# Gated cross-attention kernel: three pairs of VectorE operations in the attention loop each become one, and the values are projected in 128 columns a half

### Which function is being tuned?

```python
# x [64,128,128], ctx [64,77,128]; 16 heads of 8; keys 77 (64 "main" + 13 "rest")
q = split(layernorm(x) @ wq + bq);  k = split(ctx @ wk + bk);  v = split(ctx @ wv + bv)
logits = einsum('bhqd,bhkd->bhqk', q, k) / sqrt(8) + (1 - mask) * -1e9
attn = softmax(logits) * group_prob
x = x + tanh(g_xattn) * (einsum('bhqk,bhkd->bhqd', attn, v) @ wo + bo)
# then a second layernorm, and 32 experts of 64 with the best 4 gated in, per token
x = x + tanh(g_ffn) * experts(layernorm(x))
```

### What does the change do?

The maxima of quads 2 and 3 are one reduction over two banks, and their shifts one addition over two banks. The value weights and their bias are laid out with zeros between the heads, so that either half of the value projection is 128 columns wide, with zeros where the other half's heads stand; the value addition then covers all 128 partitions in one operation of 128 columns in place of two of 64 partitions x 64 columns. The weight tile grows from 832 to 1024 columns.

```diff
-VCOLS = HALF * DH
+VCOLS = 2 * HALF * DH
@@ VectorE, step(t)
+                logits_of = lambda r: ps[:, bank_lg[r]:bank_lg[r] + 2, 0:4 * KEYS].rearrange("p r (h k) -> p r h k", k=KEYS)
...
-                    for r in range(2, 4):
-                        dve.wait_ge(lg_done[r], t + 1)
-                        dve.tensor_reduce(negmax[:, p, 4 * r:4 * r + 4],
-                                          heads_of(ps[:, bank_lg[r], 0:4 * KEYS]),
-                                          AX.X, ALU.max, negate=True).then_inc(max_ready[2], 1)
+                    dve.wait_ge(lg_done[2], t + 1)
+                    dve.wait_ge(lg_done[3], t + 1)
+                    dve.tensor_reduce(negmax[:, p, HALF:H].rearrange("p (r h) -> p r h", r=2), logits_of(2),
+                                      AX.X, ALU.max, negate=True).then_inc(max_ready[2], 1)
...
-                    dve.wait_ge(max_ready[2], (t + 1) * 2)
+                    dve.wait_ge(max_ready[2], t + 1)
...
-                    for r in range(2, 4):
-                        v = dve.tensor_tensor(heads_of(soft[:, p, 4 * r * KEYS:4 * (r + 1) * KEYS]),
-                                              heads_of(ps[:, bank_lg[r], 0:4 * KEYS]),
-                                              negmax[:, p, 4 * r:4 * r + 4, None].broadcast_to([P, 4, KEYS]), ALU.add)
+                    v = dve.tensor_tensor(soft[:, p, HALF * KEYS:H * KEYS].rearrange("p (r h k) -> p r h k", r=2, k=KEYS), logits_of(2),
+                                          negmax[:, p, HALF:H].rearrange("p (r h) -> p r h", r=2)[:, :, :, None].broadcast_to([P, 2, 4, KEYS]), ALU.add)
...
-                    spots = lambda v: v.rearrange("p (g h d) -> p g h d", h=2, d=DH)
-                    for e in range(2):
-                        rows = slice(KMAIN * e, KMAIN * e + KMAIN)
-                        v = dve.tensor_tensor(free_dims(vmain[rows, q, DH * e:DH * e + 1], (2 * STRIP, HALF // 2), (STRIP + 2 * DH, 2), (1, DH)),
-                                              spots(ps[rows, bank_v, 0:VCOLS]), spots(bv_main[rows, :]), ALU.add)
+                    spots = lambda v: v.rearrange("p (g h d) -> p g h d", h=2, d=2 * DH)
+                    v = dve.tensor_tensor(free_dims(vmain[:, q, 0:1], (2 * STRIP, HALF // 2), (STRIP + 2 * DH, 2), (1, 2 * DH)),
+                                          spots(ps[:, bank_v, 0:VCOLS]), spots(bv_main), ALU.add)
@@ host: layout of the weights
-    wv_even_odd = np.concatenate([wv_heads[:, e::2].reshape(D, VCOLS) for e in range(2)], axis=1)
-    bv_even_odd = np.concatenate([np.tile(bv_heads[:, e::2].reshape(1, VCOLS), (KMAIN, 1)) for e in range(2)])
+    wv_even_odd = np.zeros((D, 2, HALF, 2, DH), np.float32)
+    bv_even_odd = np.zeros((2, HALF, 2, DH), np.float32)
+    for e in range(2):
+        wv_even_odd[:, e, :, e] = wv_heads[:, e::2]
+        bv_even_odd[e, :, e] = bv_heads[0, e::2]
```

More of the change, by code:

```diff
@@ L1550 @@
                   column("L0_xattn_wk_b"), rows("g_xattn"), rows("g_ffn"), headmask]
-    attn_cols = [wv_even_odd, bv_even_odd,
+    attn_cols = [wv_even_odd.reshape(D, 2 * VCOLS), np.repeat(bv_even_odd.reshape(2, VCOLS), KMAIN, axis=0),
                  inputs["L0_xattn_wv_k"], inputs["L0_xattn_wo_k"], remmask, rows("L0_xattn_wv_b"), rows("L0_xattn_wo_b")]
```

### Where does the old version spend its time?

How to read it: one execution, slowest core, us unless ns; L and a number is a source line. 1 busy time by engine, 2 the same in 40 slices (tenths; PEclk the granted TensorE clock), 3 DMA queues, 4 the chain that set the end, 5 groups by cost and what they waited for, 6 DMA issues and landing times.

```text
span 716.6 us, 21699 instructions
## 1 busy us (share of the span) xinstructions
PE 680.6 (95%) x5988; PEld 429.4 (60%) x5988; DVE 602.6 (84%) x1612; ACT 530.2 (74%) x1832; POOL 590.4 (82%) x844
## 2 busy tenths in 40 slices
PE   5898999999999999899899999999999999999997
PEld 4676777777777777677644444444444444444443
DVE  7999999999999999999888889777667776667753
ACT  5799999999999999999655656555565555555543
POOL 2668998988998989889778888888788887888885
PEclk9799999999999999999999999999999999999999
DMA  9422222222222222247309888898788898878983
GB/s 347 148 65 60 70 63 70 63 67 67 72 68 70 68 66 70 59 132 186 80 5 231 194 189 198 206 231 220 184 198 200 212 231 189 201 198 195 244 204 82
DMA packets 69706, 102.19 MB, mean 143 GB/s; under 512 B 16896, under 2 KB 52096, under 8 KB 69120
## 3 DMA queue, kind: packets, MB, share of 16 engines
q1 hardware_dynamic: 68624, 96.99, 54.6%
q10 hardware_dynamic: 1008, 4.30, 1.5%
HBM read 96.01 MB, written 5.24 MB: 141 GB/s over the span
## 4 chain that ended last, share of the span: by engine, by line
PE 56%; DVE 19%; ACT 12%; issue 8%; DMA 2%; DVEq 1%; SPq 1%; POOL 0%; POOLq 0%; ACTq 0%
PE ps L574 8%; PE ps L575 8%; PE ps L576 8%; PE ps L590 7%; PE ps L592 7%; PE ps L591 7%; ACT soft L675 7%; DVE negmax L979 3%; DVE soft L998 2%; ACT xn L688 2%; DVE negmax L962 2%; DVE sums L954 2%; DVE wT L986 2%; PE ps L458 2%; DMA ctxT<-in_ctx 2%
## 5 line engine op out<-in xcount | busy, mean ns | idle before, releaser
L1354 POOL TENSOR_TENSOR hid_lo<-hid,hid_hi 128x512 f16<-128x512 f32 x256 | 292.8, 1159 | 60.7 <-ACT hid_hi L774 48.7
L774 ACT CAST hid_hi<-hid 128x512 f16<-128x512 f32 x256 | 156.6, 617 | 152.2 <-DVE hid L1137 152.0
L1137 DVE SCALAR_TENSOR_TENSOR hid<-ps,gates_wide 128x512 f32<-128x512 f32 x256 | 176.1, 688 | 90.9 <-PE ps L576 67.0
L675 ACT ACTIVATE soft<-ps,negmax 128x77 f32<-128x77 f32 x512 | 167.2, 411 | 11.8 <-DVE negmax L962 11.0
L675 ACT ACTIVATION_READ_ACCUMULATOR soft<-ps,negmax 128x1 f32 x512 | 131.7, 292 | 0.0
L1301 POOL TENSOR_TENSOR wmain<-soft,prob_g 128x512 f32<-128x512 f32 x64 | 76.0, 1188 | 31.6 <-ACT soft L675 29.6
L574 PE MATMUL ps<-x_hi,keys_hi 128*128 128x512 f16 x256 | 97.5, 381 | 0.9 <-DVE x_all L974 0.9
L575 PE MATMUL ps<-x_lo,keys_hi 128*128 128x512 f16 x256 | 97.5, 381 | 0.0
L576 PE MATMUL ps<-x_hi,keys_lo 128*128 128x512 f16 x256 | 97.3, 380 | 0.0
L590 PE MATMUL ps<-hid_hi,values_hi 128*128 128x512 f16 x256 | 97.0, 379 | 0.2 <-POOL hid_lo L1354 0.2
L592 PE MATMUL ps<-hid_lo,values_hi 128*128 128x512 f16 x256 | 97.0, 379 | 0.0
(11 more groups left out here) (203 smaller groups left out, 1496.6 us busy)
## 6 DMA issues: line engine op xcount, KB each, us to landing
gates_wide<-gates_dram SPq DMA_DIRECT2D x256, 256.0 KB, 7.3
mask_in<-in_mask SPq DMA_DIRECT2D x64, 128.0 KB, 2.1
ctxT<-in_ctx SPq DMA_DIRECT2D x64, 102.5 KB, 2.0
probT<-in_fsideT SPq DMA_DIRECT2D x64, 64.0 KB, 2.0
out<-keys_raw SPq DMA_DIRECT2D x16, 256.0 KB, 8.0
prob_g<-in_fside SPq DMA_DIRECT2D x64, 38.5 KB, 1.8
x_all<-in_x SPq DMA_DIRECT2D x1, 1280.0 KB, 16.1
keys_raw<-in_keys ACTq DMA_DIRECT2D x1, 1024.0 KB, 10.2
```

The costliest lines, as they stand in the source:

```text
L675: v = act.activation(soft[:, p, h * KEYS:(h + 1) * KEYS], ps[:, bank_lg[r], (h - 4 * r) * KEYS:(h - 4 * r + 1) * KEYS], ACT.Exp, bias=negm ...
L774: act.copy(hid_hi[:, f % RING, :], hid[:, f % LAG, :]).then_inc(hhi_ready, 1)
L1137: dve.scalar_tensor_tensor(hid[:, f % LAG, :], ps[:, bank_u[f % UP], :], 0.0, gates_wide[:, f, :], ALU.max, ALU.mult).then_inc(hid_ready, 1)
L1354: pool.tensor_tensor(hid_lo[:, f % RING, :], hid[:, f % LAG, :], hid_hi[:, f % RING, :], ALU.subtract).then_inc(hlo_ready, 1)
```

### What were the times without the change?

| | us |
|---|---|
| median of 3 runs (lowest to highest) | 718.13 (717.42 to 718.81) |
| time of the profiled execution | 718.77 |
| its span | 716.6 |
| busy over the span: TensorE, VectorE, ScalarE, GpSimd | 680.6, 602.6, 530.2, 590.4 |
| from one L954 (first VectorE operation of a step) to the next, 62 to 78 us and 89 to 140 us | 5.18 |
| the same, 202 to 207 us (202.04 to 207.13) | 5.09 |
| the same, 270 to 286 us (270.37, 275.54, 281.03, 286.39) | 5.17, 5.49, 5.36 |
| VectorE idle before L954, at 207.13 us, ended by ScalarE's L720 | 0.17 |
| chain of waits at 190 to 206 us | ScalarE's operations and issue time alone |

### Did it help?

Change in run time: -1.2%.

| | before | after |
|---|---|---|
| median (lowest to highest), us | 717.9 (717.42 to 718.81) | 709.1 (708.69 to 709.9) |
| ratio to before, 95% interval | 1 | 0.9884 (0.9871 to 0.9896) |
| time of the profiled execution, its span | 718.77, 716.6 | 709.9, 708.1 |

The account below looks back on a forecast made before the run. VectorE was taken to set most steps, ScalarE some, with TensorE's floor about 5.0 us after. Gains of 3, 1.6, 0, 1.2 and 1 us made about 6.8 us, cut to 5 us for waits: 713.0 us, range 708.5 to 717.5.

Parts of the forecast that it names:

- VectorE's saving a step: VectorE in each attention step: 0.07 us off the maxima, 0.07 off the shifts, 0.2 off the value additions, some 0.34 us.
- TensorE's cost: Value products twice as wide on TensorE: 0.05 to 0.15 us more, as the halves may overlap; its only long wait is 0.22 us.
- The way to the other side: Wider value products not overlapped delay the logits 0.17 us in 64 steps: about 722 us; slower by over 0.2%, chance 0.08.
- Steps 8 to 27: Attention steps set by VectorE: from 5.18 to about 5.03 us each, 3 us gained in all.
- TensorE's floor: Step length that TensorE alone would allow: about 4.9 us before the change and 5.0 us after.
- Early steps: Steps 0 to 7, heavy in statistics: perhaps 0.2 us gained each, 1.6 us.
- Steps 28 to 45: Attention steps paced by ScalarE: no gain.
- Steps 46 to 53: Later attention steps: perhaps 0.15 us gained each, 1.2 us.
- The last ten steps: The end of the attention loop: 0.1 us gained each, 1 us.
- the discount of 1.8 us: Taken off the summed gain, about 6.8 us down to 5 us, for waits that turn up between three nearly full engines.

### Why was the prediction right, and which of its terms were not?

The prediction was 713.0 us, 5 us less than before, with a range of 708.5 to 717.5. Measured were 709.1 us against 717.9 us, ratio 0.9884 (0.9871 to 0.9896): the right side, and near the low end of the range.

**The main cause.** Through most of attention VectorE set the length of a step, and the change takes 0.41 us of VectorE time out of each step. With a useless VectorE operation of 0.41 us put into each step of the changed kernel, and nothing else changed, it took 716.74 us, against 717.12 us of the kernel before on the same chip (ratio 0.9991, 0.9981 to 1.0), and its steps from 18 to 27 were 5.17 us again, where the kernel before has 5.18 and the changed kernel 4.90 to 5.09. So what made the kernel faster was that time, and not the merged signals or an earlier exponential. Two smaller parts of the traces' 8.5 us don't hang on it directly: 1.0 us in step 52, which stayed gained with the useless operation in place, and 1.5 us behind attention; both are told below.

**VectorE's saving a step: predicted 0.34 us, measured 0.41.** Two operations over 308 columns of PSUM cost 0.77 us from start to start and one over 616 costs 0.70, twice 0.07 as predicted. The value pair cost 0.47 us and its successor costs 0.20, where the prediction had the successor's duration of 0.29 us beside a start-to-start distance and estimated 0.2 us saved instead of 0.27. Durations and distances between starts aren't to be mixed. With only the value addition merged (its products widened) the kernel took 712.06 us, with only the maxima and shifts merged 714.15 us, against 717.69 us: 5.6 and 3.5 us for 0.27 and 0.14 us of VectorE time a step. More time off brought more, but not in proportion: in the traces of the two, steps 3 to 63 gained 4.94 and 4.76 us. The Trainium skill says in "VectorE: DVE Perf Modes", section "Rules for kernel authors", to minimize the number of operations for chained VectorE work; by that rule, this trace agrees: each merge took 0.07 us or more, with all columns of the two quads still read.

**TensorE's cost: predicted 0.05 to 0.15 us a step, taken from its wait.** Right for the size, and for the wait as far as there is one. With the wide value products alone put into the kernel before, the pair took 0.44 us instead of 0.34, TensorE's wait for ScalarE's qT fell from 0.30 to 0.20 us, and the kernel took 718.11 us against 717.69, ratio 1.0005 (0.9996 to 1.0015). The way to the other side, wide products that delay all logits, did not happen. (Its sum was off as well: 0.17 us in 64 steps is 10.9 us, and even the 8 us that it named lead to 726 us from 718, not to 722.) In the changed kernel TensorE has no wait left in steps 19 to 27, so there the 0.10 us may cost something; no run took the width away with all else kept.

**By stages, predicted against the traces.** Steps 8 to 27: 3 us predicted, 0.15 us each, and 2.8 measured, but not evenly: 0.05 us in steps 8 to 12, 0.56 in steps 13 to 18 and 2.2 in steps 19 to 27, 0.24 each, which ended up at 4.94 us, below the 5.0 us that the prediction had as TensorE's floor. That the sum agrees is partly luck. Early steps: 1.6 us predicted for steps 0 to 7, 2.1 measured in steps 3 to 7, which VectorE's statistics fill as well, 0.43 us a step on average. Steps 28 to 45, paced by ScalarE: nothing predicted, 0.2 us lost. Steps 46 to 53, with the gates: 1.2 us predicted, 2.0 measured; half of it is step 52, which fell from 6.26 to 5.27 us, in which VectorE's last gate operation had started 0.10 us behind a GpSimd operation and taken 1.32 us, and now starts first and takes 0.47. The last ten steps: 1 us predicted, 0.2 measured; they were not VectorE's, with steps of 4.90 and 5.03 us in the kernel before and much the same after. The sum, 6.8 predicted and 6.9 measured over steps 3 to 63, agrees because these misses cancel.

**The step that failed** is the last one of the sum: from 6.8 us some was dropped "for waits that turn up between three nearly full engines". Such waits turned up (VectorE waits 10.3 us for the long exponential in the changed kernel, 1.7 before), but the stages together gained 6.9 us with them, so the discount of 1.8 us had nothing to stand for. In steps 8 to 27, where a floor of about 5.0 us had already capped the gain, it counted the same thing twice. The other missing term is the stretch behind attention, at nothing in the prediction: the profiled executions differ there by 1.5 us, where TensorE ran the first expert products at 1.2 GHz before (granted clock 0.54 from 354.0 to 357.7 us, behind a wait of 1.63 us) and at 2.4 GHz after (granted 1.00, wait 1.45 us). How many of the other executions had it is not on record, so what it makes of the medians' 8.8 us, and whether the change makes it rarer, stays open.

**What limits the kernel now.** In the loop VectorE's own operations would allow 5.18 - 0.41 = 4.77 us a step; steps settle at 4.90 and 4.98 us in turn, 4.94 on average, so some 0.17 of the 0.41 us is not kept there. ScalarE is alone on the chain of waits from 110 to 121 us, but TensorE is as full: in steps 19 to 27 they are busy 44.44 and 44.43 of 44.44 us, and neither waits for anything. Which of the two sets the step was not tried. In steps 13 to 18 the lengths swing more widely, between 4.78 and 5.62 us; why they need six steps to settle was not isolated.

### What carries over to other kernels?

Where the profile shows one engine with no idle time in front of any operation of a repeated step, and the others with waits, the distances from start to start of its operations add up to the step, and what a merge takes off that sum comes back until the next engine has no wait left: 5.18 us less 0.14 gave steps of 5.05, less 0.41 gave 4.94 on average, with ScalarE and TensorE both full. Between the two it needn't come back whole: 5.18 less 0.27 gave 4.90 and 5.11 in turn. Compute that floor once, stage by stage, and don't discount a second time for it. A filler, a useless operation of exactly the removed time, put into the changed kernel, is a cheap test of whether time on one engine is the whole cause, and its own distance from start to start has to be read before it is believed: 0.33 us of filler against 0.41 removed left 2.5 us unexplained.

### What did the runs show of the hardware?

- Two value products that write different halves of the partitions: doubling both from 64 to 128 columns raised the pair from 0.34 to 0.44 us, while one full-height product of 128 columns takes 0.39 us. The halves overlap to a large part.
- A reduction and an addition may run over two PSUM banks in one operation: 616 columns took 0.78 and 0.79 us, like the 0.79 us of the reduction over 616 columns in SBUF.
- VectorE's gsel, which reads two tiles in SBUF, took 0.38 to 0.47 us when it started ahead of GpSimd's wmain and 1.32 us when it started 0.10 us behind it, in both kernels where that happened (the kernel before and the one with the wide products alone); in the three kernels where gsel started 0.02 or 0.03 us ahead (maxima and shifts alone merged, and the two with a filler), wmain took 1.31 us instead of 1.19. The Trainium skill states in "GPSIMD Engine Reference", section "1. Specifications", that GpSimd shares its SBUF interfaces with VectorE and contends with VectorE operations that have two SBUF inputs; by that rule, the trace agrees, and it shows an uneven price: some 0.9 us for gsel when it came second, 0.12 us for wmain.
- The lower TensorE clock at the drain (granted 0.54 over 3.7 us) appeared in two of eight profiled executions, those with the longest waits of TensorE in front of the output product L476 (1.63 and 1.70 us; 1.35 to 1.60 us in the others). The time from step 64 to the end was 364.45 and 364.89 us in them, against 362.89 to 363.45 us in the other six. No run changed that wait alone, so that the wait brings the clock down is not shown.
